# Tower steps spread over three chunks, an earlier first sum, and near weights summed by a reduction, in an embedding interaction kernel

### What does this kernel compute?

```python
e = jnp.stack([tbl_0[ids[:, 0]], ..., tbl_31[ids[:, 31]]], axis=1)   # (512, 32, 32)
# _L0_rec_ref(e, W0, W1):
x = e
for W in (W0, W1):                 # (1024, 128), (4096, 128)
    prev = x.shape[1]
    z = jnp.einsum('bhd,bmd->bhmd', e, x).reshape(b, 32 * prev, 32)
    x = jnp.einsum('bpd,pj->bjd', z, W)
    res.append(x)
z = jnp.sum(jnp.concatenate(res, axis=1), axis=-1)                   # (512, 256)
h = jnp.concatenate([z, dense_ctx], axis=1)                          # (512, 272)
h = jnp.maximum(h @ W_top1 + b_top1, 0.0)                            # 512 wide
h = jnp.maximum(h @ W_top2 + b_top2, 0.0)                            # 256 wide
y = h @ W_top3                                                       # (512, 1)
```

### Which lines change?

The first sum (`sum_chunks(0)`) is taken ahead of chunk 3, and each later sum up to that of chunk 13 in the turn of its second chunk; before, the first two stood in the turns of chunks 3 and 4. VectorE forms the products of chunk 3 before it saves the far sums of chunk 2. The three steps of a tower tile stand in three turns in a row (chunk 6, 7, 8 for the first tile, 8, 9, 10 for the second, 12, 13, 14 for the third) instead of one. On ScalarE the copy of the tile's interaction sums stands ahead of the near sums of its turn, the layers' activations stand behind the near sums and ahead of the next chunk's blocks, and the output's copy stands at the head of its turn. `form_moved_near` adds its two terms with a reduction over an innermost pair of one view in place of an addition of two views.

```diff
--- before.py
+++ after.py
@@ -241,14 +241,12 @@
 
         def sums_in_turn(c):
 
-            if c < 2 * EARLY - 1:
-                return c - EARLY, c - EARLY + 1
             if c < NC - 2:
                 return c // 2, c // 2 + c % 2
             return c - NC + 2 + NP - 1, c - NC + 2 + NP
 
-        def tower_in_turn(c):
-            return {6: 0, 8: 1, 12: 2}.get(c)
+
+        TOWER_AT = (6, 8, 12)
 
         def v_bank(n):
             return 4 + n % 3
@@ -379,11 +377,13 @@
                     n, row = F4 - s, near_row(s, quarter, 0)
                     i, j = quarter * F4, quarter * F4 + s
                     for c, nc_ in others(quarter):
-                        last = nc.vector.tensor_tensor(
+                        first, second = left_at(i, j, c), left_at(j, i, c)
+                        by_field = left_at(i, j, c + 1) - first
+                        by_pair = left_at(i + 1, j + 1, c) - first if n > 1 else 0
+                        last = nc.vector.tensor_reduce(
                             moved_near[:, c:c + nc_, row:row + n],
-                            left_view(i, j, c, (((0, 0, 1), nc_), ((1, 1, 0), n) if n > 1 else ((0, 0, 0), 1))),
-                            left_view(j, i, c, (((0, 0, 1), nc_), ((1, 1, 0), n) if n > 1 else ((0, 0, 0), 1))),
-                            ALU.add)
+                            view(left, first, (by_field, nc_), (by_pair, n), (second - first, 2)),
+                            mybir.AxisListType.X, ALU.add)
                 return last
 
             def form_moved_near_squares():
@@ -486,8 +486,11 @@
             save_far(1)
             for k in range(NN):
                 add_moved(k)
+            turn_rows(EARLY)
+            form_products(EARLY)
             save_far(EARLY - 1)
-            for c in range(EARLY, NC):
+            save_far(EARLY)
+            for c in range(EARLY + 1, NC):
                 turn_rows(c)
                 form_products(c)
                 save_far(c)
@@ -605,19 +608,22 @@
             save_near(EARLY - 1)
             for _ in form_blocks(EARLY):
                 pass
+            save_parts(0)
             for c in range(EARLY, NC):
+                if c - 2 in TOWER_AT:
+                    tower_step(2, TOWER_AT.index(c - 2))
+                if c in TOWER_AT:
+                    save_x(TOWER_AT.index(c))
                 save_near(c)
+                for step in range(2):
+                    if c - step in TOWER_AT:
+                        tower_step(step, TOWER_AT.index(c - step))
                 if c < NC - 1:
                     for _ in form_blocks(c + 1):
                         pass
                 first, last = sums_in_turn(c)
                 for n in range(first, last):
                     save_parts(n)
-                t = tower_in_turn(c)
-                if t is not None:
-                    save_x(t)
-                    for step in range(3):
-                        tower_step(step, t)
             save_x(T - 1)
 
             for half in range(2):
@@ -810,19 +816,21 @@
             pe.wait_ge(w0_packed, 16 * Q)
             pe.wait_ge(v_added, NN)
             pe.wait_ge(v_saved, NEAR_AT)
+            sum_chunks(0)
             added = 0
             for c in range(EARLY, NC):
                 form_chunk(c)
+                if c - 2 in TOWER_AT:
+                    tower_step(2, TOWER_AT.index(c - 2))
                 first, last = sums_in_turn(c)
-                t = tower_in_turn(c)
-                for n in range(added, first if t is None else 2 * t + 2):
+                for n in range(added, first):
                     add_parts(n)
-                    added = n + 1
+                added = first
+                for step in range(2):
+                    if c - step in TOWER_AT:
+                        tower_step(step, TOWER_AT.index(c - step))
                 for n in range(first, last):
                     sum_chunks(n)
-                if t is not None:
-                    for step in range(3):
-                        tower_step(step, t)
             add_parts(NP)
 
             pe.wait_ge(y_saved, T - 1)
```

### Where does the old version spend its time?

One profiled execution on the slowest core, in us unless ns is written; L12 is line 12 of the kernel. 1 busy time (PEld: TensorE's weight loads), 2 busy tenths in 40 slices (PEclk: granted clock), 3 DMA queues, 4 the chain that ended last, 5 costly groups with the idle time before them and its releaser, 6 DMA issues.

```text
span 227.4 us, 9260 instructions
## 1 busy us (share of the span) xinstructions
PE 183.0 (80%) x4074; PEld 156.6 (69%) x4074; DVE 129.8 (57%) x445; ACT 116.4 (51%) x320; POOL 131.2 (58%) x150
## 2 busy tenths in 40 slices
PE   3699999886548999893689937898299567999796
PEld 3255554675447999893678927797299566998785
DVE  4705899999849273919219190284673820649600
ACT  2146879894623554537318081282736632547532
POOL 5777878877777777777777777777772000000000
PEclk9999999999956999998599976999679956999999
DMA  5994000010000000000010000000000000000000
GB/s 137 281 262 124 10 12 12 8 17 14 16 17 14 17 17 17 15 17 17 12 17 18 17 14 14 14 17 14 17 16 10 4 0 3 3 3 7 3 6 0
DMA packets 12492, 7.03 MB, mean 31 GB/s; under 512 B 3346, under 2 KB 12178, under 8 KB 12452
## 3 DMA queue, kind: packets, MB, share of 16 engines
q1 hardware_dynamic: 8356, 4.33, 7.6%
q0 software_dynamic: 4096, 2.11, 5.5%
HBM read 6.43 MB, written 0.00 MB: 28 GB/s over the span
## 4 chain that ended last, share of the span: by engine, by line
PE 72%; ACT 18%; issue 4%; DMA 3%; DVE 2%; SPq 1%; ACTq 0%; DVEq 0%
PE psum L639 70%; ACT blocks L513 4%; ACT w_sb L540 3%; DMA w_sb<-in_L_rec_W 3%; ACT left_space L540 2%; ACT near_first L530 2%; PE psum L687 2%; ACT left_space L530 1%; ACT left_space L562 1%; ACT v_far L519 1%; ACT left_space L558 1%; ACT stems L504 1%; DVE pairs L437 1%; ACT pairs L506 1%; DVE pairs L442 1%
## 5 line engine op out<-in xcount | busy, mean ns | idle before, releaser
L301 POOL DMA_INDIRECT rows<-in_rows,idx x128 | 130.0, 1015 | 40.3 <-issue 38.4
L639 PE MATMUL psum<-blocks,pairs 64*64 64x32 f32 (+1 forms) x2048 | 38.7, 230 | 3.5 <-issue 3.5
L639 PE MATMUL psum<-left_space,top 128*128 128x128 f32 (+1 forms) x144 | 25.5, 346 | 17.6 <-ACT left_space L552 13.1
L639 PEld LDWEIGHTS psum<-blocks,pairs 64*64 64x64 f32 x2048 | 36.7, 146 | 4.2 <-issue 4.1
L639 PEld LDWEIGHTS psum<-left_space,top 128*128 128x128 f32 (+1 forms) x144 | 22.2, 241 | 20.3 <-ACT left_space L552 13.7
L454 DVE COPY left_space<-psum 128x512 f32<-128x512 f32 x8 | 5.5, 692 | 44.9 <-PE psum L639 44.9
L513 ACT COPY blocks<-stems 32x256 f32<-32x256 f32 x64 | 25.5, 398 | 0.6
L639 PE MATMUL psum<-w_rest,w_sb 128*128 128x400 f32 x64 | 24.4, 546 | 0.9 <-DMA w_sb<-in_L_rec_W 0.9
L437 DVE TENSOR_TENSOR pairs<-psum,stems 128x224 f32<-128x224 f32 (+6 forms) x112 | 23.9, 284 | 0.5
L639 PEld LDWEIGHTS psum<-w_rest,w_sb 128*128 128x128 f32 x64 | 13.3, 209 | 11.9 <-issue 4.8
L639 PE MATMUL psum<-blocks,stems 64*64 64x64 f32 x512 | 12.0, 236 | 11.5 <-ACT blocks L513 6.2
(11 more groups left out here) (82 smaller groups left out, 236.2 us busy)
## 6 DMA issues: line engine op xcount, KB each, us to landing
w_sb<-in_L_rec_W SPq DMA_DIRECT2D x4, 512.0 KB, 7.9
rows<-in_rows,idx POOLq DMA_INDIRECT x128, 2.4
top<-in_W_top SPq DMA_DIRECT2D x2, 512.0 KB
w_space<-in_L_rec_W SPq DMA_DIRECT2D x2, 256.0 KB, 3.0
w_sb<-in_L_rec_W SPq DMA_DIRECT2D x4, 128.0 KB, 5.2
ids_sb<-in_ids SPq DMA_DIRECT2D x1, 64.0 KB, 1.8
dense<-in_dense_ctx SPq DMA_DIRECT2D x1, 32.0 KB, 5.0
top_ctx<-in_W_top SPq DMA_DIRECT2D x1, 32.0 KB
```

The lines of the kernel that those rows point to most:

```text
L301: pool.indirect_dma_start(rows[:, c % CT, j * D:(j + 1) * D], None, table, bass.IndirectOffsetOnAxis(idx[:, g:g + 1], 0)).then_inc(gathere ...
L639: return nc.tensor.matmul(*args, **kw)
```

### How fast was the old version?

| | |
|---|---|
| median of 3 runs | 232.84 us (229.06 to 234.01) |
| profiled execution, its own time | 229.21 us |
| its span in the profile | 227.4 us |
| mean granted clock of TensorE | 0.91 of full speed |
| TensorE matmuls busy | 183.0 us, 80% |
| GpSimd busy | 131.2 us, 58% |
| VectorE busy | 129.8 us, 57% |
| ScalarE busy | 116.4 us, 51% |

### What happened to the run time?

The edit saved 5.0% of the run time.

The kernel after the change takes 219.0 us (median of 4 runs, 218.16 to 219.59); the kernel before beside it took 233.4 us (229.06 to 238.28). The ratio is 0.950 with a 95% interval of 0.938 to 0.961: faster by some 5%. The time forecast was 222 us (215 to 228).

A forecast was written before the change was run, and what follows sets the result against it. TensorE was taken to bound the kernel from about 60 us on. Three towers gain 14 us, 12 net of output stores; the low clock may give 6 back; likeliest gain 9 to 10, so 222 us, range 215 to 228.

The forecast's parts named there:

- the earlier first sum: Ahead of chunk 3: fills the 4.73 us wait there but leaves a like wait before chunk 5; nothing gained.
- The wait for the interaction sums: First tower: TensorE waits 4.71 us for ScalarE's copy; with both activations 6.1 us, some 18 us over three towers.
- Some 3 us of wait remain at each tower: Behind each tower's layer 1: the next chunk's blocks still come late, so some 3 us of wait stay.
- Layer 1 at full clock: First tower's layer 1: 3.78 us read as the lower clock, against layer 2's 2.05; 1.7 us to gain.
- The output's copy delays the chunks behind turns 10 and 14 by 1 us each: Turns of chunks 10 and 14: storing the output ahead of the near sums costs about 1 us each.
- The low clock behind the shorter waits gives 6 us back: Three chunks behind the waits: if 3 us idle still lowers the clock, about 2 us each, 6 us lost.
- The moved near weights: VectorE's 56 sums of 226 ns: a reduction of 96 elements should cost about the same; nothing gained.
- The rival that had been named: VectorE ahead of chunk 2: doubled reduction price adds 12 us, some 6 on the path; 230 us; same 0.12, slower 0.04.

### Why was the prediction right in its time, and wrong in some terms?

The forecast was 222 us, a gain of 9 to 10, and the kernel took 219.0. (The two don't quite meet: taken from the median before, 232.84 us, that gain gives 223 to 224 us, and from the profiled execution, 229.21 us, 219 to 220.) The direction and the main cause were right: spreading the tower's steps and copying the interaction sums ahead of the near sums takes the tower's waits away. With this alone put into the kernel before it took 218.5 us, 0.954 of the kernel before (0.942 to 0.967). Two terms that were set at nothing, the reductions and the earlier first sum, weren't nothing. By the medians one cost 3.8 us and the other brought 3.3, so they nearly cancel: that the time came out so near is in part luck.

**The wait for the interaction sums: right.** ScalarE's copy of them stood behind the near sums, squares and blocks of its turn (5.3 us in the first tower, 103.55 to 108.88 us). Before, TensorE stood 13.1 us in three waits for that copy and 4.2 us in six for the activations. In the kernel after, none of these nine is left.

**Some 3 us of wait remain at each tower, since the next chunk's blocks aren't ready: right.** Measured in the kernel after, behind layer 1 of each tower: 2.75, 3.22 and 3.22 us. This is why the gain is not the whole 17.3 us: the waits for blocks grew from 6.2 to 15.4 us.

**Layer 1 at full clock: right.** It took 3.78 us behind the long wait and takes 2.05 in all three towers now. The granted clock was 0.50 between 135 and 140 us of the kernel before, in the middle of a layer 1, and 1.00 between 105 and 110 us of the kernel after. Overlooked was that the third tower's layer 2 took 3.78 us before, too (at 188.28 us).

**The output's copy delays the chunks behind turns 10 and 14 by 1 us each: too high.** The waits there, in the kernel after and before, are 4.93 against 4.86 us and 1.31 against 1.39.

**The low clock behind the shorter waits gives 6 us back: right in kind and near in size.** In the profiled execution of the kernel after, chunk 7 (after 2.75 us) runs at full speed, 2.6 us from its first matmul to the next work. Chunk 9 takes 3.96 us, and chunk 13 4.68 with layer 2 at 3.39 instead of 2.05 behind it: 1.4 + 2.1 + 1.3 = 4.8 us. With additions in place of the reductions the same sum over the three chunks, each with the layer 2 behind it, was 1.5 + 1.5 + 3.4 = 6.3 us in the execution that was profiled.

From the end of chunk 6 to the last matmul's end the kernel before took 122.1 us and the kernel after 110.6: a gain of 11.5 us, where 12 less 6 at most, 9 to 10 likeliest, was forecast.

**"The moved near weights: nothing gained there", and nothing lost: this step failed.** It took a reduction over 128 elements that lay otherwise in memory (268 ns) for the price of these, and so a reduction of 96 for about that of an addition. By shape (busy us, mean ns), before and then after:

```profile
L382 DVE TENSOR_TENSOR moved_near<-left_space 128x48 f32<-128x48 f32 x8 | 1.8, 229 | 0.0
L382 DVE TENSOR_TENSOR moved_near<-left_space 128x112 f32<-128x112 f32 x4 | 1.4, 357 | 0.0
...
L383 DVE TENSOR_REDUCE moved_near<-left_space 128x48 f32<-128x96 f32 x8 | 2.5, 316 | 0.0
L383 DVE TENSOR_REDUCE moved_near<-left_space 128x112 f32<-128x224 f32 x4 | 1.9, 481 | 0.0
```

A reduction of 96 elements took 316 ns where the addition took 229, and one of 128 elements, the count of the row that had been taken for the price, took 361 ns here. The 56 instructions take 12.6 us on VectorE, where the additions took 8.9. VectorE has no slack there: chunk 1 waits for its copies, and started at 49.63 us, where it starts at 46.27 with the additions put back. Put back so, the kernel takes 215.2 us instead of 219.0. The rival that had been named was reductions at twice the price, 12 us more on VectorE, with some 6 of them on the path. Measured were 3.7 us more on VectorE, of which 3.4 stood on the path at chunk 1: less work than the rival had, but nearly all of it on the path. In a probe of 112 sums in the layout of the kernel's widest ones the reduction took 0.55 us and the addition 0.39; with the pair side by side, or the sums, the reduction took 0.38 to 0.40.

On this the Trainium skill, "VectorE: DVE Perf Modes", section "Rules for kernel authors", calls the reduction the slowest operation of VectorE and advises restructuring; the kernel's 12.6 us for reductions against 8.9 for additions agree. "Vector Engine (DVE) Microarchitecture Reference" of the Trainium skill, section 5.2, states that a port reaches its full rate only where consecutive elements come in runs of at least two adjacent 4-byte words; the probe's 0.55 against 0.38 us for the reduction and 0.39 against 0.27 for the addition agree, while the reduction with the pair 384 elements apart and neighbouring sums contiguous (0.40 us) paid almost nothing, which that rule alone would not give.

**"Nothing gained" by the earlier first sum: right alone, not beside the spread towers.** The forecast had it fill the wait before chunk 3 and leave a like one before chunk 5. Alone it brought nothing that can be measured (ratio 1.002, 0.995 to 1.009). Added to the spread towers, with additions in both, it took the kernel from 218.5 to 215.2 us by the medians, though the two profiled executions differ by only 1.1 us. The wait did only move, from chunk 3 (4.88 us with the towers alone) to chunk 5 (5.00). The end of chunk 6 came 2.0 us earlier. Up to there, TensorE also stood 2.4 us in three gaps behind chunk 2, which nothing in the profile explains, with the late first sum, and 1.1 us in one with the early one. What makes those gaps, and how much of the 3.3 us belongs to the first sum, is not settled.

**Which part of the tower's move does it.** With the three steps together again and only the copy left ahead, the kernel takes 223.6 us; spreading them takes it to 219.0. The copy ahead lets layer 1 fill the wait for the blocks: the next chunk starts 9.5 us behind the first tower's chunk instead of 13.6. Spreading takes away the two activation waits, and moves layers 2 and 3 out of the gap into turns where TensorE has no wait in front of them. But a wait for the next chunk's blocks takes the place of the first activation's. With the steps together TensorE waited 11.0 us for activations and 6.3 for blocks, and spread 15.4 us for blocks, only 1.9 us less. Why the whole is 4.6 us shorter by the medians, and 3.2 in the profiled executions, is thus shown only in part.

### What carries over to other kernels?

When a small dependent chain stalls an engine, look first at what stands ahead of its producer in the other engine's order: here one copy moved ahead of 5 us of other work let a layer run inside a wait that was there anyway. Count what of that wait stays, since the next work has its own cause to be late. And price an instruction by a row with the same layout, not only the same element count, before it goes onto an engine without slack.

### What was not expected of the hardware?

The same 112 sums of pairs took a reduction 0.55 us with strides of 416 elements and the pair 384 apart, and 0.38 us with the pair side by side; an addition of two views took 0.39 us with those strides and 0.27 with neighbouring sums contiguous. After waits of much the same length TensorE's clock did not always fall. In the kernel after, behind 2.75 us chunk 7 ran its first 32 matmuls in 0.69 us, behind 3.22 us chunk 9 took 1.13 us for them, and behind another 3.22 us chunk 13 took 0.69 us and slowed down only afterwards. With the towers spread and nothing else changed, chunk 7 stood behind the same layer 1 and the same 2.75 us, and took 1.13 us for them: the granted clock was 0.57 from 109 to 113 us there, and 1.00 from 111.3 to 115 us in the kernel after.
